# A four-layer transformer block on one core: the feed-forward bias moved to GpSimd, routing cut into short steps, and the order of work at the start of both phases

### Which function is being tuned?

```
x = x + window_attention(layer_norm(x))                 # L0, 14 x 14 windows, relative positions
x = x + (gelu(layer_norm(x) @ fc1_w + fc1_b) @ fc2_w + fc2_b)
x = x + global_attention(group_norm(x))                 # L1, relative positions
t = t + causal_attention(layer_norm(t))                 # L2, sequences of 512 = 2 images
# L2 mixture of experts: 8 experts, each token to its best two
probs = softmax(flat @ router_w.T);  topk_probs, topk_idx = top_k(probs, 2)
outs = silu(flat @ w1[e].T) @ w2[e].T
t = t + weighted_sum_of_the_two_chosen(outs)
t = t + attention(layer_norm(t)) @ w_out + b_out        # L3
t = t + nested_expert_ffn(layer_norm(t))                # L3, capacity routing, gelu, hidden attention
```

### What does the change do?

The bias of the second feed-forward product was a product of a one-row weight with ones; it is now added to x on GpSimd, after x has been normed, and VectorE's residual waits for it. The choice of experts and the first table of tiles, each one piece on VectorE before, yield between groups of instructions; the scatters of twelve tiles go in pieces of two or three with other GpSimd work between them. The first gathers wait for tile counts (`down_mm`) and go image by image; the last load of weights waits for them. In the first turn of the second phase the second image is normed after the expert tiles, and its products are woven into `PLAIN`, which has six unused products. More unused products (`fill`) stand ahead of waits in the first run of both phases, seven in the first and nine in the second.

```
-PLAIN = "SSTSSTSSVTSSVSV"
+PLAIN = "SnSnWTSnWSWTSWSVTSWSVSWV"
+FIRST_HOPS = 6
+ROWS_A = 8
-TILE_ORDER = "ccPcMcMcMcMcMcM" + "rM" * 7 + "M" * (TILES - 15) + "nnnnMM"
+TILE_ORDER = "ccPcMcMcMcMcMcM" + "rM" * 7 + "M" * (TILES - 15) + "nnMM"
...
 def start_b(q, run, jobs, ahead=None):
     first, hidden, b1, b2 = jobs
-    for started in ahead or [first(q, im) for im in range(IMGS)]:
-        for _ in started:
-            pass
-    run(q, L3, 0, PLAIN)
+    started = ahead or [first(q, im) for im in range(IMGS)]
+    for _ in started[0]:
+        pass
+    for _ in range(FIRST_HOPS):
+        next(started[1], None)
+    run(q, L3, 0, PLAIN, n=started[1])
...
             sp.wait_ge(down_mm, TILES)
+            sp.wait_ge(gathered[0][IMGS - 1], 16 * 4)
             for dst, src in loads_ffn:
                 sp.dma_start(dst, src).then_inc(ld_ffn, 16)
... (TensorE, first_a)
+                if q.starting and not im:
+                    pe.wait_ge(ld_qkv, 16 * len(loads_qkv))
+                    for _ in range(3):
+                        fill(ps[:, 4, NTOK:T])
                 pe.wait_ge(*q.next("n_rows"))
...
+                if q.starting and not im:
+                    for _ in range(4):
+                        fill(ps[:, 4, NTOK:T])
                 pe.wait_ge(*q.next("n_xt0"))
... (TensorE, chain_a1)
-                    mm(o, ones[0:1, :], fc2b[:, :], True, False)
                     for m in range(NM):
...
-                        last = mm(o, hid[:, m, i * 128:(i + 1) * 128], fc2[:, m, :], False, m == NM - 1)
+                        last = mm(o, hid[:, m, i * 128:(i + 1) * 128], fc2[:, m, :], m == 0, m == NM - 1)
... (TensorE, first_b)
+                if q.starting and im:
+                    for _ in range(4):
+                        fill(ps[:, 6, NTOK:T])
                 pe.wait_ge(*q.next("n_rows"))
...
+                if q.starting:
+                    for _ in range(2):
+                        fill(ps[:, 6, NTOK:T])
                 pe.wait_ge(*q.next("n_xt"))
...
+                if q.starting and im:
+                    fill(ps[:, 6, NTOK:T])
                 if im:
                     pe.wait_ge(*q.next("n_q01_ready"))
... (GpSimd)
+                            if turn == 0:
+                                pool.wait_ge(down_mm, min(SAFE + 2 + i + k, TILES))
                             pool.indirect_dma_start(
                                 gy[:, turn % 2, k, i, :], None, placed_rows[:, :],
...
+            def add_bias(q, im):
+                dst = x[:, 2 * im:2 * im + 2, 0:D]
+                pool.wait_ge(sa.sem["rows_ready"], ROWS_A * q.turn + 2 * im + 1)
+                pool.tensor_tensor(dst, dst, fc2b[:, :].unsqueeze(1).to_broadcast([128, 2, D]), ALU.add).then_inc(biased, 1)
... (GpSimd, round_a)
                 for im in range(IMGS):
                     rstd_b(q, 0, im)
+                    add_bias(q, im)
+                    if not more and im == 1:
+                        scatter(2, 4, 1)
                     rstd_groups(q)
-                    if not more:
-                        scatter(im * LATE // 2, (im + 1) * LATE // 2, 1)
+                    if not more and im == 0:
+                        pool.wait_ge(sa.sem["pv_mm"], QUADS * (6 * (TURNS - 1) + 2))
+                        scatter(0, 2, 1)
+                    elif not more:
+                        scatter(4, 6, 1)
                 for im in range(IMGS):
                     rstd_b(q, 0, im)
+                    if not more:
+                        scatter(6 + 3 * im, 9 + 3 * im, 1)
... (VectorE, chain_a1)
+                dve.wait_ge(biased, IMGS * q.turn + im + 1)
                 residual(q, "fc2_mm", 7, im).then_inc(*q.adds("rows_ready"))
... (VectorE, chain_a2; first_table yields after every few instructions)
-                if q.turn == TURNS - 1 and im == 0:
-                    first_table()
+                if q.turn == TURNS - 1:
+                    next(first_listed, None)
                 yield
+                if q.turn == TURNS - 1:
+                    next(first_listed, None)
                 yield from later_norm(q, im, False)
... (VectorE, after the expert tiles and the clears of the second phase's buffers)
+            for _ in normed_rows:
+                pass
```

More of the change, by code:

```diff
@@ L422, in program @@
         tri = sb("tri", 128, 128)
-        fc2b = sb("fc2b", 1, D)
+        fc2b = sb("fc2b", 128, D)
         ggrp = sb("ggrp", CH, CH)
@@ L430, in program @@
                           "ld_ffn"))
-        set_up, const_ready, set_b, ffn2_summed = sem("set_up"), sem("const_ready"), sem("set_b"), sem("ffn2_summed")
+        biased, set_up, const_ready, set_b, ffn2_summed = sem("biased"), sem("set_up"), sem("const_ready"), sem("set_b"), sem("ffn2_summed")
         stored = sem("stored")
@@ L1397, in scatter, with gather @@
                                                 xl[:, t, 0:D], None).then_inc(scattered, 16)
-            def gather(turn):
+            def gather(turn, images=range(IMGS)):
                 if turn >= 2:
                     pool.wait_ge(combined, IMGS * (turn - 1))
-                for im in range(IMGS):
+                    pool.wait_ge(sbb.sem["choice_mm"], 2 * IMGS * (turn - 1))
+                for im in images:
                     for i in (2 * im, 2 * im + 1):
                         for k in range(2):
+                            if turn == 0:
+                                pool.wait_ge(down_mm, min(SAFE + 2 + i + k, TILES))
                             pool.indirect_dma_start(
@@ L1473, in _ @@
                 pool.wait_ge(landed, 16 * len(range(n, SAFE, 4)))
-            gather(0)
             q = Port(sbb)
             for im in range(IMGS):
+                gather(0, [im])
                 rstd_b(q, 1, im)
@@ L1736, in chain_a1 @@
                 keep_xt1(im, 2).then_inc(*q.adds("xt1_ready"))
-                if q.turn == TURNS - 1 and im == 0:
-                    for _ in choose(0, LATE, 1):
-                        pass
+                choosing = choose(0, LATE, 1) if q.turn == TURNS - 1 and im == 0 else iter(())
+                next(choosing, None)
                 yield
                 for _ in range(4):
+                    next(choosing, None)
                     yield
+                dve.wait_ge(biased, IMGS * q.turn + im + 1)
                 residual(q, "fc2_mm", 7, im).then_inc(*q.adds("rows_ready"))
@@ L1818, in choose @@
                     after(dve.tensor_tensor(one, z if k else p, wide, ALU.is_equal))
+                    yield
                     after(dve.tensor_tensor(one, one, rating, ALU.mult))
@@ L1891, in first_table @@
                 after(dve.tensor_tensor(room[:, 0:2 * E2], own0[:, 0:2 * E2], own16, ALU.add))
+            first_listed = first_table()
             def second_table():
@@ L2108, in route @@
                 next(choosing)
+                next(choosing)
                 yield
-                next(choosing, None)
+                for _ in choosing:
+                    pass
                 yield
@@ L2157, in _ @@
             begun = [first_b(qb, im) for im in range(IMGS)]
-            tiles(TILE_ORDER, begin, tile, c=chain_a3(q, 1), r=route(), n=norms())
+            normed_rows = norms()
+            tiles(TILE_ORDER, begin, tile, c=chain_a3(q, 1), r=route(), n=normed_rows)
             q = qb
@@ L2285 @@
     a["fc2"] = i["L0_conv_fc2_w"].reshape(MLP // 128, 128, D).transpose(1, 0, 2)
-    a["fc2b"] = i["L0_conv_fc2_b"].reshape(1, D)
+    a["fc2b"] = np.tile(i["L0_conv_fc2_b"].reshape(1, D), (128, 1))
     cols = np.zeros((CH + 1, 2, 4), np.float32)
```

### Where does the old version spend its time?

How to read it: one execution, slowest core, us unless ns; L and a number is a source line. 1 busy time by engine, 2 the same in 40 slices (tenths; PEclk the granted TensorE clock), 3 DMA queues, 4 the chain that set the end, 5 groups by cost and what they waited for, 6 DMA issues and landing times.

```text
span 1959.0 us, 35036 instructions
## 1 busy us (share of the span) xinstructions
PE 1748.8 (89%) x15214; PEld 1355.3 (69%) x15214; DVE 745.2 (38%) x1885; ACT 549.7 (28%) x828; POOL 137.5 (7%) x173
## 2 busy tenths in 40 slices
PE   5989998989998899998989798897899999999898
PEld 4767766767767777677767667896466666666666
DVE  3232344223254313434313333312363463464552
ACT  1233232232231233231312133111243243243332
POOL 1000000000000000000021100103011011010000
PEclk9899999899999899999879799898599899899999
DMA  9400000000000000000000033663000000000000
GB/s 310 181 2 1 1 1 1 1 2 1 2 1 2 1 1 1 1 2 1 2 25 13 13 100 102 177 183 109 1 1 17 9 1 17 9 1 1 9 1 9
DMA packets 28269, 64.27 MB, mean 33 GB/s; under 512 B 4170, under 2 KB 20398, under 8 KB 26357
## 3 DMA queue, kind: packets, MB, share of 16 engines
q1 hardware_dynamic: 19430, 51.91, 8.2%
q0 software_dynamic: 3072, 6.30, 1.0%
q10 hardware_dynamic: 5616, 3.84, 0.6%
HBM read 40.20 MB, written 21.82 MB: 32 GB/s over the span
## 4 chain that ended last, share of the span: by engine, by line
PE 78%; DVE 13%; ACT 3%; issue 3%; DMA 1%; another core or an unknown queue 1%; POOL 0%; SPq 0%; ACTq 0%; DVEq 0%; POOLq 0%
PE ps L528 65%; DVE neg L1620 6%; PE ps L758 3%; PE ps L748 3%; PE ps L645 2%; ACT ring L1138 1%; PE ps L703 1%; PE ps L959 1%; DVE neg L1618 1%; PE ps L600 1%; PE ps L559 1%; DVE moms L1683 1%; PE ps L588 1%; DVE qm L1633 1%
## 5 line engine op out<-in xcount | busy, mean ns | idle before, releaser
L1138 ACT ACTIVATE ring<-ps 128x1024 f32<-128x1024 f32 (+1 forms) x240 | 232.9, 981 | 462.8 <-PE ps L528 372.7
L1620 DVE TENSOR_REDUCE neg<-ps 128x4 f32<-128x1024 f32 x192 | 234.4, 1224 | 271.8 <-PE ps L528 271.6
L528 PE MATMUL ps<-kz,qt 32*128 32x256 f32 x1152 | 171.7, 429 | 53.3 <-DVE negp L1612 22.5
L528 PE MATMUL ps<-qm,kz 32*128 32x256 f32 x1152 | 169.8, 425 | 7.8 <-ACT ring L1138 4.3
L528 PEld LDWEIGHTS ps<-kz,qt 32*128 32x128 f32 x1152 | 96.2, 199 | 92.4 <-DVE neg L1620 32.1
L528 PE MATMUL ps<-xt,lw 97*128 97x256 f32 x480 | 134.1, 431 | 6.2 <-ACT xp L1217 3.8
L528 PE MATMUL ps<-ident 128*128 128x256 f32 x400 | 129.2, 405 | 5.7 <-ACT relt L1197 5.7
L528 PE MATMUL ps<-rw,relt 32*128 32x256 f32 (+1 forms) x864 | 128.1, 408 | 0.7 <-ACT xt L1173 0.7
L1415 POOL TENSOR_TENSOR rstds<-ves,nhalf 128x2 f32<-128x2 f32 x56 | 39.3, 702 | 1262.3 <-DVE ves L1690 1262.3
L528 PEld LDWEIGHTS ps<-xt,lw 97*128 97x128 f32 x480 | 97.2, 211 | 33.9 <-issue 7.0
L528 PEld LDWEIGHTS ps<-qm,kz 32*128 32x128 f32 x1152 | 94.6, 198 | 26.5 <-issue 11.6
(11 more groups left out here) (285 smaller groups left out, 2995.3 us busy)
## 6 DMA issues: line engine op xcount, KB each, us to landing
rw<-in_moe SPq DMA_DIRECT2D x39, 384.0 KB, 3.6
rows_by_expert<-late SPq DMA_DIRECT2D x8, 1536.0 KB, 22.7
rw<-rows_by_expert SPq DMA_DIRECT2D x39, 96.0 KB, 2.9
rows_by_expert<-zone ACTq DMA_DIRECT2D x39, 96.0 KB
lw<-in_lw SPq DMA_DIRECT2D x3, 720.0 KB
rw<-in_relw SPq DMA_DIRECT2D x1, 2048.0 KB
lw<-in_moe SPq DMA_DIRECT2D x1, 1920.0 KB, 8.4
rw<-in_relw SPq DMA_DIRECT2D x1, 1792.0 KB
```

The lines of the kernel that those rows point to most:

```text
L528: return pe.matmul(o, w, m, start=start, stop=stop)
L1138: act.activation(dst, src, ACT.Exp).then_inc(*q.adds("exp_done"))
L1620: ins = dve.tensor_reduce(at, ps[:, b:b + 2, :].rearrange("p j (f k) -> p j f k", f=2), AX.X, ALU.max, negate=True)
```

### What were the times without the change?

| What | Value |
|---|---|
| median of 3 runs | 1961.37 us |
| profiled execution, its span | 1961.11 us, 1959.0 us |
| TensorE busy | 1748.8 us (89%) |
| VectorE, ScalarE, POOL busy | 745.2, 549.7, 137.5 us |
| mean granted TensorE clock | 0.933 |
| chain that ended last, by engine | PE 78%, DVE 13%, ACT 3%, issue 3% |

### Did it help?

Change in run time: -3.0%.

The changed kernel takes 1903.92 us in the median (1884.11 to 1920.44, ten runs) beside 1960.18 us of the kernel before in the same series (1947.51 to 1971.10). The ratio is 0.9704 with a 95% interval of 0.9664 to 0.9745, so about 58 us of 1960 are gone (50 to 66). The ratio compares runs in the faster state alone, which leaves out two of the ten after (1910.22 and 1920.44 us). The profiled execution took 1891.12 us with a span of 1889.3 us, which is one of its faster ones; the two profiles lie 69.7 us apart, more than the medians do.

The account below looks back on a forecast made before the run. The prediction took TensorE, busy for 89% of the span, to bound the kernel. It summed 5.5 us (bias) + 14 (routing) + 14 (second phase) = 33.5 us and, with some loss, forecast 1930 us, range 1910 to 1948.

Parts of the forecast that it names:

- the start of the second phase: Second phase, where TensorE stands still from 1345 to 1350, then runs at low clock for 100 us: 14 us to gain.
- about 4 us: Second phase, TensorE's standstill while VectorE norms both images: saving claimed from norming the second image later.
- about 10 us more: Second phase: gain from interleaving the second image's products and filling gaps, limited by VectorE's maxima at 1.24 us.
- some 60% of a slice: Second phase, the 100 us after the standstill: TensorE taken as busy for only this share, clock 0.67 and 0.85.
- The bias: 32 one-row passes on fc2b at 0.17 us issue time each: 5.5 us gone; added POOL additions cost nothing.
- Routing: Between 960 and 1150 us: short steps remove the 5.1 us and most of 4.6 us; with returning clock, 14 us.
- The 5.7 us behind ScalarE: Routing, 960 to 1150 us: TensorE's loss behind a ScalarE copy, releaser not named, which may stay.
- The prediction's rival: Clock falls anyway, 22 fills cost some 19 us at half clock, routing stalls stay: 1975 us; slower by over 0.5%: 0.02.

### Why was the prediction wrong?

The forecast was faster, and it was faster; the time was not. 1930 us with a range of 1910 to 1948 was forecast, 1903.92 us was measured. The saving is about 58 us where 33.5 us were summed and 31 us given.

**The main cause of the gain is the start of the second phase:** the second image normed later, its products woven into the first attention, fifteen unused products, and the gathers and the last load timed. With that part alone put on the old kernel the ratio was 0.9846 (0.9784 to 0.9909), about 30 us (18 to 42), over half of the 58. The prediction gave it 14 us, and this is the step that failed. It had two faults.

- It took "about 4 us" for the later norm and "about 10 us more" for weaving and filling, since VectorE's maxima at 1.24 us would limit the run. The stretch from the first gathered row to the first residual went from 79.2 to 57.9 us with this part alone, 21.3 us; in the changed kernel 8 us of that lie ahead of the first maximum and 13 us behind it. Ahead of it the old kernel did not only stand still for 5 us: the sixteen passes behind the standstill took 6.98 us at half clock, and 3.73 us in the changed kernel. Behind it the maxima did stay at 1.24 us, but they alternate with TensorE's scores and don't overlap with them here, so the halving of the scores from 2.03 to 1.09 us came off the chain in full. The prediction also took TensorE to be busy for only some 60% of a slice there, which one slice of 5 us shows (2.92 us of 5.00); over the 41 us at half clock it was busy for 33.04 us, so there was more for the clock to give back. The gain has two halves, each seen without the other: the unused products in the old order gave 69.6 us, the new order without them, in the changed kernel, 68.7 us, both together 58.0 us. The clock in the stretch was 0.68 before, 0.88 and 0.75 with either half, and 1.00 with both.
- It gave nothing to the timing of the gathers and of the last load. With the whole second start except that timing the ratio was 0.9900 (0.9860 to 0.9940), about 20 us, and the expert tiles before the stretch and the run behind it took 140.2 and 130.6 us, as in the old kernel; with it they took 133.7 and 124.9 us. Some 12 us hang on this timing. It is not chance: in five kernels with the old timing the two take 140.0 to 142.6 and 129.2 to 130.6 us, in three with the new one 133.7 to 135.9 and 124.9 to 125.6 us.

**The bias was the right size, as far as it can be measured.** The prediction took the 32 one-row passes at 5.5 us and the additions on GpSimd at nothing. With the bias part alone the ratio was 0.9946 (0.9914 to 0.9978), 10.6 us with 4 to 17 as the interval, and no one waits for the additions of 0.93 us. A tempting reading of the profile after, that one-row products pull TensorE's clock down, because its steady turns are 6.5 to 7.8 us shorter, does not hold: with the bias part alone these turns took 283.4 us at a clock of 0.96, and one with the passes in it took 276.1 us at 0.99.

**Routing is not shown to be mis-sized.** 14 us were predicted, and routing in short steps alone gave 8.8 us (1 to 17), an interval that holds the 14. Its last turn shortened from 301.7 to 292.0 us: the waits behind a copy of ScalarE, behind the table and for issue fell by 9.2 us, but other waits grew, so that TensorE's idle time fell by 6.5 us and its busy time by 3.2 us. Whether the clock came back with it stays open: 0.91 after 0.90 there, but 0.93 in the changed kernel, whose turn took 286.0 us. The 5.7 us behind ScalarE, which the prediction left in place, are gone from the list; a wait of 3.5 us for another of its copies stands there.

**The prediction's rival was far off.** It had the clock fall all the same and the unused products run on TensorE's path at half clock, with 1975 us. They held the clock instead: the changed kernel without those of the second start has the stretch at 68.7 us, with them at 58.0 us.

**What stays open.** The three parts measured alone come to 0.54 + 1.54 + 0.45 = 2.53% of the time, 49.6 us, and the whole to 2.96%. The 8 us between lie inside the intervals. The seven unused products at the start of the first phase were not run alone; the stretch up to the first residual took 106.7 us before and 102.6 us after, but 111.2 us in another kernel with the same start, so no effect of theirs is shown. Which of the waits, for tiles, for the choice of tokens or ahead of the last load, shortens the expert tiles and the run behind was not tried apart.

### What carries over to other kernels?

Where a chain alternates between a short burst of TensorE and a step of another engine, look at the granted clock of that stretch first: at half clock a burst takes about twice as long (2.03 us beside 1.09), and an unused product in the wait can win back more than it costs: here the stretch went from 79.2 to 69.6 us with unused products alone. Of the clock the Trainium skill says in TensorE: Matmul & The Clock Gate, in the section "What's actually happening": "the default state is throttled, and activity releases the throttle"; the trace agrees, with the stretch at 0.68 before, at 0.88 with the waits filled and at 1.00 with the woven order too. And a transfer that GpSimd issues is not free for the others just because nobody waits for it: keep its bursts away from places where TensorE runs many short passes.

Of a single profile of a kernel whose clock wanders, trust a stretch only where its clock is the same in both, or where several kernels show it.

### What did the runs show of the hardware that was not expected?

- While GpSimd issued a burst of eight indirect transfers, about 1.27 us apart (eight starts in 8.9 us), TensorE's passes of one column came with issue gaps of 0.5 to 1.2 us between them, though all they waited for was there by the records. In the next 6 us the granted clock was 0.50. With the burst behind these passes the gaps of the whole stretch fell from 3.8 us to 1.5 us. What the two share is not shown.
- In the same steady turn, with the same code, one kernel's execution held TensorE's clock at 0.99 and another's at 0.95, with 249.67 and 261.59 us of busy time for the same 2534 recorded passes. The turns took 276.1 and 287.0 us, so a single execution can carry some 11 us of chance in one such turn.
- TensorE's clock fell to half behind the first maximum of the old first attention of the second phase and stayed there for 41 us (1374.5 to 1415.4 us). No wait inside was longer than 1.3 us by the records: what TensorE did was short bursts of scores between maxima of 1.24 us. In the 14.5 us before the fall, at full clock, it had been busy for 10.75 us, with short waits for copies of ScalarE between.
